# Ternary stage: rows clipped at the scaled maximum, the maximum over partitions taken through TensorE

## The edit

The rows are clipped directly, at plus and minus gamma*(QB-EPS)/QB, on VectorE with two per-partition operands, straight from `flipped`; the product is then in the rows' own scale, so the scalars that follow hold the weight mean alone. The maximum over partitions is found in another way: the identity matrix is multiplied by each partition's peak, a product with a matrix of ones puts all 128 peaks on every partition, and VectorE reduces them. GpSimd only fills the matrix of ones.

```diff
--- before.py
+++ after.py
@@ -1772,16 +1772,17 @@
 
         raw, mv, sd, rs = sb("raw", [P, G, 6]), sb("mv", [P, G, 2]), sb("sd", [P, G]), sb("rs", [P, G])
         offset, grs, zt = sb("offset", [P, G]), sb("grs", [P, G]), sb("zt", [P, G, z.D])
-        large, xt = sb("large", [P, DC, z.GT]), sb("xt", [P, DC, z.GT])
+        xt = sb("xt", [P, DC, z.GT])
+        spread, ones = [ctx.enter_context(nc.sbuf_tensor("t_" + name, [P, P], F32)) for name in ("spread", "ones")]
         one = lambda name: ctx.enter_context(nc.sbuf_tensor("t_" + name, [P, 1], F32))
-        peak, gamma, inv, factor, gain, gain2 = (one(x) for x in ("peak", "gamma", "inv", "factor", "gain", "gain2"))
+        peak, gamma, most, least, w_mean2 = (one(x) for x in ("peak", "gamma", "most", "least", "w_mean2"))
         stored = sems(nc, "t_stored0", "t_stored1")
-        (peak_ready, gamma_ready, setup, enlarged, xt_ready, y_ready, raw_done, mv_ready, sd_ready, rs_ready,
+        (ones_ready, spread_ready, peaks_ready, setup, w_mean2_ready, xt_ready, y_ready, raw_done, mv_ready, sd_ready, rs_ready,
          grs_ready, offset_ready, shifted, zt_ready, added) = sems(nc, *["t_" + x for x in (
-             "peak_ready", "gamma_ready", "setup", "enlarged", "xt_ready", "y_ready", "raw_done", "mv_ready",
+             "ones_ready", "spread_ready", "peaks_ready", "setup", "w_mean2_ready", "xt_ready", "y_ready", "raw_done", "mv_ready",
              "sd_ready", "rs_ready", "grs_ready", "offset_ready", "shifted", "zt_ready", "added")])
         block = ctx.enter_context(nc.Block())
-        SETUP = 6
+        all_peaks = m.bank[4][:, 0:P]
 
         def banks(u):
             return [m.psum[:, 2 * u + t // 2, (t % 2) * z.D:(t % 2 + 1) * z.D] for t in range(G)]
@@ -1805,23 +1806,22 @@
                 ins.then_inc(setup, 1)
                 dve.wait_ge(setup, count[0])
 
-            dve.tensor_reduce(peak[:, :], m.peaks[:, :], AX.X, ALU.max).then_inc(peak_ready, 1)
-            dve.wait_ge(gamma_ready, 1)
-            did(dve.reciprocal(inv[:, :], gamma[:, :]))
-            did(dve.tensor_scalar(factor[:, :], inv[:, :], QB, None, ALU.mult))
-            did(dve.tensor_scalar(gain[:, :], gamma[:, :], m.w_mean[:, 0:1], None, ALU.mult))
-            did(dve.tensor_scalar(gain[:, :], gain[:, :], 1.0 / QB, None, ALU.mult))
-            did(dve.tensor_tensor(gain2[:, :], gain[:, :], gain[:, :], ALU.mult))
-            dve.sem_inc(setup, 1)
+            did(dve.tensor_reduce(peak[:, :], m.peaks[:, :], AX.X, ALU.max))
+            dve.tensor_scalar(spread[:, :], m.ident[:, :], peak[:, 0:1], None, ALU.mult).then_inc(spread_ready, 1)
+            dve.tensor_tensor(w_mean2[:, :], m.w_mean[:, :], m.w_mean[:, :], ALU.mult).then_inc(w_mean2_ready, 1)
+            dve.wait_ge(peaks_ready, 1)
+            did(dve.tensor_reduce(gamma[:, :], all_peaks, AX.X, ALU.max))
+            dve.tensor_scalar(most[:, :], gamma[:, :], (QB - EPS) / QB, None, ALU.mult).then_inc(setup, 1)
+            dve.tensor_scalar(least[:, :], gamma[:, :], (EPS - QB) / QB, None, ALU.mult).then_inc(setup, 1)
+            dve.wait_ge(setup, 4)
             dve.sem_inc(xt_ready, 2)
             dve.sem_inc(added, 2)
 
             def clip(i, u):
                 n = 2 * i + u
-                dve.wait_ge(enlarged, n + 1)
                 dve.wait_ge(y_ready, n + 1)
-                dve.tensor_scalar(xt[u][:, :, :], large[u][:, :, :], EPS - QB, QB - EPS, ALU.max, ALU.min
-                                  ).then_inc(xt_ready, 1)
+                dve.tensor_scalar(xt[u][:, :, :], flipped[:, bass.ds(n, 1), :, :].rearrange("p n c t -> p (n c) t"),
+                                  least[:, 0:1], most[:, 0:1], ALU.max, ALU.min).then_inc(xt_ready, 1)
 
             def measure(i, u):
                 n = 2 * i + u
@@ -1832,7 +1832,7 @@
                 n = 2 * i + u
                 dve.wait_ge(zt_ready, n + 1)
                 inverse(dve, sd[u], rs[u], sd_ready, rs_ready, n)
-                dve.tensor_scalar(grs[u][:, :], rs[u][:, :], gain[:, 0:1], None, ALU.mult).then_inc(grs_ready, 1)
+                dve.tensor_scalar(grs[u][:, :], rs[u][:, :], m.w_mean[:, 0:1], None, ALU.mult).then_inc(grs_ready, 1)
                 dve.wait_ge(grs_ready, n + 1)
                 dve.tensor_tensor(offset[u][:, :], mv[u][:, :, 0], grs[u][:, :], ALU.mult).then_inc(offset_ready, 1)
                 dve.wait_ge(offset_ready, n + 1)
@@ -1849,22 +1849,15 @@
 
         @block.gpsimd
         def _(pool):
-            pool.wait_ge(peak_ready, 1)
-            pool.partition_all_reduce(gamma[:, :], peak[:, :], P, bass.bass_isa.ReduceOp.max).then_inc(gamma_ready, 1)
+            pool.memset(ones[:, :], 1.0).then_inc(ones_ready, 1)
 
         @block.scalar
         def _(act):
-            act.wait_ge(setup, SETUP)
+            act.wait_ge(w_mean2_ready, 1)
             act.sem_inc(zt_ready, 2)
 
-            def enlarge(i, u):
-                n = 2 * i + u
-                act.wait_ge(xt_ready, n + 1)
-                act.activation(large[u][:, :, :], flipped[:, bass.ds(n, 1), :, :].rearrange("p n c t -> p (n c) t"),
-                               ACT.Copy, scale=factor[:, 0:1]).then_inc(enlarged, 1)
-
             def root(i, u):
-                deviation(act, mv[u], sd[u], m.eps, mv_ready, sd_ready, 2 * i + u, scale=gain2[:, 0:1])
+                deviation(act, mv[u], sd[u], m.eps, mv_ready, sd_ready, 2 * i + u, scale=w_mean2[:, 0:1])
 
             def sums(i, u):
                 n = 2 * i + u
@@ -1875,11 +1868,14 @@
                                           scale=grs[u][:, t:t + 1])
                 last.then_inc(zt_ready, 1)
 
-            streamed(act, GROUPS, (0, enlarge), (2, sums), (1, root))
+            streamed(act, GROUPS, (2, sums), (1, root))
 
         @block.tensor
         def _(pe):
             pe.sem_inc(y_ready, 2)
+            pe.wait_ge(ones_ready, 1)
+            pe.wait_ge(spread_ready, 1)
+            pe.matmul(all_peaks, ones[:, :], spread[:, :], start=True, stop=True).then_inc(peaks_ready, 1)
 
             def project(i, u):
                 n = 2 * i + u
```

## The computation

```python
def _L1_ffn_ref(x, weight, ln_gamma, ln_beta):          # x is (8, 1024, 256), float32
    LN_EPS, EPS, QB = 0.001, 1e-05, 128.0
    mu = jnp.mean(x, axis=-1, keepdims=True)
    var = jnp.var(x, axis=-1, keepdims=True)
    xn = (x - mu) * jax.lax.rsqrt(var + LN_EPS) * ln_gamma + ln_beta
    beta = jnp.mean(jnp.abs(weight))
    w_q = jnp.clip(ste_round(weight / (beta + EPS)), -1.0, 1.0)
    gamma = jnp.max(jnp.abs(xn))                        # one number over all rows
    xq = jnp.clip(xn * QB / gamma, -QB + EPS, QB - EPS)
    y = jnp.einsum('bsd,du->bsu', xq, w_q)
    return y * (gamma * beta / QB)
...
    x = x + _layernorm(_L1_ffn_ref(_layernorm(x, axis=-1), ...), axis=-1)   # _layernorm: eps 1e-05
    return x
```

## The kernel as it stood

| | |
|---|---|
| median of 3 runs | 2800.76 us (2800.25 to 2806.41) |
| profiled execution, its own time | 2800.65 us |
| its span | 2798.9 us |
| mean granted TensorE clock | 0.957 |
| busy PE / DVE / ACT / POOL | 2453.4 / 2199.1 / 1770.1 / 562.9 us |
| the last pass | from about 2700 us to the end |

### Its profile

How to read it: one execution, slowest core, us unless ns; L and a number is a source line. 1 busy time by engine, 2 the same in 40 slices (tenths; PEclk the granted TensorE clock), 3 DMA queues, 4 the chain that set the end, 5 groups by cost and what they waited for, 6 DMA issues and landing times. The chain is left out here.

```text
span 2798.9 us, 57238 instructions
## 1 busy us (share of the span) xinstructions
PE 2453.4 (88%) x15239; PEld 1154.6 (41%) x15239; DVE 2199.1 (79%) x5740; ACT 1770.1 (63%) x2700; POOL 562.9 (20%) x644
## 2 busy tenths in 40 slices
PE   5888999999999999568999997994999999996756
PEld 3442333333333333255666665653233333333545
DVE  6887999999999998286777767996666676666968
ACT  2452666666666666317777756884778788873546
POOL 1543212121111111240000000222222222222300
PEclk9996999999999999899999998997999999998979
DMA  6985353535353533350000002556867776664503
GB/s 186 287 281 119 78 111 76 113 76 111 78 109 79 106 83 83 98 169 1 0 0 0 0 0 76 180 187 180 161 143 143 150 140 145 142 139 116 148 9 118
DMA packets 224106, 309.46 MB, mean 111 GB/s; under 512 B 32416, under 2 KB 170352, under 8 KB 211952
## 3 DMA queue, kind: packets, MB, share of 16 engines
q1 hardware_dynamic: 223616, 307.47, 45.7%
q10 hardware_dynamic: 432, 1.31, 0.2%
HBM read 181.29 MB, written 126.88 MB: 110 GB/s over the span
## 5 line engine op out<-in xcount | busy, mean ns | idle before, releaser
L947 ACT ACTIVATE a_p<-psum 128x1024 f32<-128x1024 f32 (+1 forms) x640 | 567.0, 941 | 303.3 <-PE psum L1045 303.1
L947 ACT ACTIVATE b_p<-psum 128x512 f32<-128x512 f32 (+2 forms) x640 | 444.2, 749 | 146.0 <-PE psum L1045 142.9
L999 DVE CUSTOM_DVE_ANT_0 a_dump<-psum,a_bias 128x128 bf16<-128x128 f32 (+3 forms) x1024 | 446.2, 488 | 56.1 <-PE psum L1034 48.4
L997 DVE TENSOR_REDUCE a_peak<-psum 128x1 f32<-128x512 f32 x512 | 334.7, 688 | 27.8 <-PE psum L1034 25.2
L976 DVE COPY b_twin<-psum 128x512 f32<-128x512 f32 (+1 forms) x320 | 204.0, 637 | 165.6 <-PE psum L1045 162.3
L1045 PE MATMUL psum<-b_qs,b_ks 96*128 96x512 bf16 (+3 forms) x1536 | 307.1, 330 | 29.6 <-DMA b_vs<-values 29.6
L1061 PE MATMUL psum<-b_p,b_vs 128*32 128x512 f32 (+3 forms) x3072 | 314.7, 497 | 6.4 <-POOL b_p L919 6.4
L919 POOL TENSOR_SCALAR_AFFINE_SELECT a_p<-a_p 128x512 f32<-128x512 f32 x256 | 163.0, 637 | 752.4 <-ACT a_p L947 740.9
L1034 PE MATMUL psum<-a_ks,a_qs 96*128 96x128 bf16 (+2 forms) x1008 | 277.3, 333 | 19.0 <-DVE a_peak L999 14.0
L919 POOL TENSOR_SCALAR_AFFINE_SELECT b_p<-b_p 128x512 f32<-128x512 f32 x256 | 160.0, 637 | 441.6 <-DVE b_p L979 430.3
L1045 PE MATMUL psum<-a_qs,a_ks 98*128 98x512 bf16 x1008 | 233.9, 327 | 13.1 <-DMA a_qs<-a_rows 10.9
(11 more groups left out here) (197 smaller groups left out, 3648.2 us busy)
## 6 DMA issues: line engine op xcount, KB each, us to landing
qk_parts<-l_parts SPq DMA_DIRECT2D x96, 256.0 KB, 3.2
qk_parts<-g_parts SPq DMA_DIRECT2D x96, 256.0 KB, 3.1
values<-l_vx SPq DMA_DIRECT2D x64, 256.0 KB, 3.4
sums<-a_osb SPq DMA_DIRECT2D x64, 256.0 KB, 2.1
m_num<-sums SPq DMA_DIRECT2D x64, 256.0 KB, 3.7
m_inv<-reciprocals SPq DMA_DIRECT2D x64, 256.0 KB, 4.5
values<-g_vx SPq DMA_DIRECT2D x64, 256.0 KB, 2.9
sums<-b_osb SPq DMA_DIRECT2D x64, 256.0 KB, 3.2
```

Of the source, the lines that this page charges most:

```text
L947: act.activation(p[s % SLOTS][:, 2 * k:2 * k + heads, cols], m.psum[:, at:at + heads, cols], ACT.Exp if softmax else ACT.Square, scale=z.D ...
L997: last = dve.tensor_reduce(dst, piece, AX.X, ALU.max)
L999: last = dve.tensor_tensor_reduce(dump[c % SRING][:, at:at + w], piece, bias[:, 512 - w:], 1.0, NEG, ALU.add, ALU.max, dst)
```

## Expected

The last pass's head waits for the maximum of all rows, then VectorE sets the pace. 2800.8 - 6.2 (head) + 1.7 (clip operands) + 0.8 (address) = 2797.1 us; predicted 2797.0, range 2793.8 to 2801.0.

## On the chip

New time over old: 0.9986, so close to no change.

| | before | after |
|---|---|---|
| median of 18 runs each | 2800.41 us | 2796.61 us |
| lowest to highest | 2798.49 to 2806.41 | 2792.20 to 2800.48 |
| profiled execution, its own time | 2800.65 | 2793.97 |
| its span | 2798.9 | 2792.3 |
| last pass: first reduction to last addition | 94.26 | 90.73 |

The ratio is 0.9986, 95% interval 0.9979 to 0.9992: 2.2 to 5.9 us less. The forecast was 2797.0 us. Of the 6.6 us between the two spans 3.1 lie ahead of the last pass, in code that both kernels share (the pass begins at 2700.49 and at 2697.36 us). In the last pass, the only code that the change touches, the pair differs by 94.26 - 90.73 = 3.53 us.

The account below looks back on a forecast made before the run.

Parts of the forecast that it names:

- the head falls from 9.37 to about 3.2 us: Head of the last pass, up to the first product: new way to the maximum takes about 3.2 us, 6.2 us less.
- GpSimd's stretch: Head of the last pass: GpSimd's reduction over partitions, ending at 2706.64, listed first among the things removed from the head.
- VectorE sets the pace in the loop: Loop after the head: VectorE busy 17.5 of 20 us, its gaps short waits on itself; sixteen groups of about 4.9 us.
- two per-partition bounds: Clip on VectorE in the loop: two operands take about 800 ns, 0.11 us more per group, 1.7 us in all.
- the address: Clip's source address now moves with the loop: may add 0.05 us per group, 0.8 us.
- the clock's climb: First product, after the head: the clock's climb during it only moves earlier; no time added for it.
- freeing ScalarE of the enlarging: Loop: the enlarging leaves ScalarE, where it was slack (13.7 of 20 us busy), and buys nothing.
- The way to slower: Clip loses its fast rate: about 1.2 us, 0.5 more in 16 groups, 2802.6 us; slower by over 0.2%: chance 0.03.

## Looking back

### Why the prediction was right in its sum, and where its terms failed

The main cause of the 3.8 us (ratio 0.9986) is that the maximum over partitions no longer waits for GpSimd to switch to its reduction from other kinds of work. In the kernel before, GpSimd changed its configuration at 2700.5 us and began its 0.38 us of reduction at 2706.26. With the kernel before left as it is but for one more such reduction some 30 us earlier, on a tile nobody reads, the head of the last pass (first reduction to first product of the groups) fell from 9.37 to 3.84 us by itself, and the kernel took 2797.96 us against 2801.23. The trace agrees with the Trainium skill, GPSIMD Engine Reference, "Instruction dispatch", by which the first call of a freshly loaded GpSimd kernel pays about 6 us: here it was 5.6 to 5.8 us.

The account of the last pass in the two traces: head -6.19, first product to first statistics +0.44, direct clip +0.50 (from passes at equal clock where the last pass was run eight times in a row), one dip of the clock to half +1.72 (what is left), together -3.53 us. Step by step:

- That the head falls from 9.37 to about 3.2 us: right, 3.18. With the maximum through TensorE alone the head was 4.95 us (4.4 less); with the direct clip alone it was 7.39 us (2.0 less).
- GpSimd's stretch as the thing removed: the size was right, its nature was not seen. It is no price of the reduction: in passes repeated back to back the old head took 3.83 us, and with GpSimd's reduction and the direct clip 2.06 us, less than the 3.19 us through TensorE.
- That VectorE sets the pace in the loop: failed for the kernel before, narrowly. VectorE was 17.5 of 20 us busy, but 60% of the chain of waits was products and ScalarE. A round trip of scales, ScalarE's application, product and statistics set the pace at 9.79 us per two groups, and VectorE had about 0.1 us of room per group beside it. In the kernel after VectorE does set the pace.
- That two per-partition bounds cost 0.11 us more per group, 1.7 us in all, and the address 0.8 us: failed. Each clip did get 0.118 us longer (812 against 694 ns), and the idle time before it 0.05 us longer (0.31 to 0.36 us at one clip), but the two terms together cost 0.50 us a pass, not 2.5. The distance of every second group grew by 0.08 us, while the two clips in it grew by 0.24; the rest went into that room. With constants as the changed clip's bounds the stretch behind the head took 79.74 and 79.99 us without a dip, between 79.57 of the old clip and 80.07 of the new.
- That the clock's climb from 1.2 to 2.4 GHz during the first product only moves earlier: failed. From the first product to the first statistics 5.74 us passed instead of 5.30, as the clock rose 4.0 instead of 3.2 us after that product, and the clock fell once more after TensorE had rested for 1.9 us, which cost 1.72 us. Together 2.16 us, by luck close to the 2.0 us by which the clip had been priced too high. That is why the sum, -3.7 forecast and -3.5 in the pair, came out.
- That freeing ScalarE of the enlarging buys nothing in the loop: right. Its busy time fell from 13.68 to 9.33 of 20 us and the groups did not come faster.

The way to slower that the prediction named, a clip of 1.2 us, did not occur. The clock's share belongs in part to chance and in part to the change. How long after the first product the clock rises varies between 2.9 and 6.2 us in passes of the same code, and the stretch from first product to first statistics with it (5.2 to 6.8 us in eight passes of the kernel before), so the 0.44 us are chance. Where it rose 3.5 to 4.2 us after, as in the kernel after, none of 8 passes with the old clip had a dip and all 6 with the direct one did; where it rose by 3.3 us, as in the kernel before, no pass of either had one. Over all passes run eight times in a row there were 16 dips in 16 passes against 9 in 16. Why the direct clip does this stays open, and so does its price on average: runs of the same kernel scatter by some 8 us, and no kernel that keeps TensorE busy through the rests was tried.

### What to carry to other kernels

When one short instruction of GpSimd starts 5 to 6 us after its input is there, look for a configuration change on its queue, with work of another kind ahead of it, before replacing it: the price is that of the switch, and one more reduction in an idle stretch took 5.5 us off the head here, where the whole change took 6.2. That reduction and the direct clip were not tried together; where the last pass was repeated and GpSimd had already switched, the head with the direct clip was 2.06 us. Before pricing a longer operation on the busiest engine at its full length, look at who holds the chain of waits: at 88% busy VectorE still had 0.1 us of room per group beside the round trip, and 1.9 us of longer clips cost 0.5. And to value a change of some microseconds in a stage where TensorE rests now and then, compare passes with equally many clock dips; one dip weighed 1.7 us, half of what the whole change brought.

### What the runs showed of the hardware that was not expected

- Idleness alone does not bring GpSimd's 5.6 to 5.8 us back: after 93 us without work the next partition reduction started about 0.1 us after its input. Other kinds of work do: the kernel before had made such a reduction at 29.4 us and paid again at 2700.5 us.
- TensorE's granted clock fell to half after rests of 1.9 us between stretches of products of 3.7 us and more, in some passes and not in others of the same program. The Trainium skill, TensorE: Matmul & The Clock Gate, "HAM oscillation", tells of such falls back to the half clock between bursts of products; the trace agrees that they occur, at a price of 1.7 us each here.
- At equal clock the stretch behind the head repeats to 0.03 us (79.55 to 79.58 us in nine passes with the old clip), so a difference of 0.1 us against it can be read; with the changed clip at constant bounds two such passes differed by 0.25 us.
- Two per-partition operands instead of constants lengthened a tensor-scalar operation of 1024 elements per partition by 118 ns (812 against 694 ns); the estimate made from other widths beforehand was about 110 ns.
